# Second-layer weight loads issued behind the last transposes of the first attention, with bound and bias split exchanged

## The chip, the cores and the metric

The kernel runs on all 8 cores of one Trainium2 chip. The cores don't exchange anything: each computes its own two tiles of 128 rows of the result and repeats the work that these need. The time is the device time of the slowest core, in microseconds. A core has five engines with instruction streams of their own: PE (matmuls), DVE (vector), ACT (activations), POOL (general) and SP (here it only issues DMAs, all from one queue).

## What is computed

Two transformer layers, each an attention and a feed-forward part with residual and layer norm, on `x` of 2 x 1024 x 128 with 16 heads of 64:

```python
x = L0_attn_x
x = _layernorm(x + _L0_attn_ref(x, wq, wk, wv, wo))          # causal softmax attention
x = _layernorm(x + _L0_ffn_ref(x, weight_q, weight_scale, bias))   # one int8-quantised matmul
x = _layernorm(x + _L1_attn_ref(x, Wqkv_w, Wqkv_b, Wo_w, Wo_b, ghost))  # causal, ghost term in the sum
x = _layernorm(x + _L1_ffn_ref(x, w1, w2, h1, h2, w3))       # silu gate, two gelu layers, 512 wide

# the attention of the first layer
q, k, v = (proj(wq), proj(wk), proj(wv))
scores = jnp.einsum('bhqd,bhkd->bhqk', q, k) * scale
probs = jax.nn.softmax(jnp.where(causal, scores, -jnp.inf), axis=-1)
out = jnp.einsum('bhqk,bhkd->bhqd', probs, v)
return jnp.einsum('bse,he->bsh', out, wo)
```

## The kernel before

Every engine walks through one list of steps, `PLAN`, and takes from it what is its own. The order within an engine is thus the order of the list; across engines only semaphores order the work.

The first attention is computed for all 1024 rows of a batch. It has 32 rounds (`ROUNDS`), numbered n = 0 to 31, four per pair of heads. A round takes two tiles of queries, a BIG one and a LITTLE one, for the two heads e = 0, 1 of its pair. PE makes the scores (`scores`, L806), DVE masks and negates them with the row maximum (L1121), ACT takes the exponentials twice, as a 16-bit high part (`hl_job`, L992) and in 32 bits (`p_job`, L994), DVE makes the high part of the LITTLE tile (L1256), and POOL subtracts high from full to make the low part (L609, four pieces per round). Then SP transposes high and low together by DMA, one DMA_TRANSPOSE of 128 x 2304 16-bit elements per head and round (`pT_job<-hl_job`, L525), and PE multiplies the result with the values three rounds later (`values`, L813 to L815), DVE dividing by the sums (L1149, L1150). In the plan the step `("hi", n)` is the one that issues the two transposes of round n. It stands one round late, so `("hi", 30)` lies in round 31 and `("hi", 31)` at the start of the output. `hl_job` has three slots per head, so ACT's first exponential of round 31 waits for the transposes of round 28.

Then comes the output of the first attention, in four parts of two row tiles each (`output(0, part)`). A part is six items: four of PE transposes of the attention output (`oT`, L654 on PE), evacuated by ACT and DVE (L908, L1078), and two projections of 32 matmuls in all (`proj`, L736), evacuated by DVE (L1083). The parts 0 to 2 are preceded by the values of rounds 29, 30 and 31. Each has one small extra step between its two projections. Before the change these are:

- part 0: `("bounds", 1)`. DVE takes the largest magnitude of the second layer's value weights in `w_vo` (L1199, L1206), after waiting for their load. POOL later reduces it over the partitions (L579), at the step `("scale", 1)`.
- part 1: `("bias_parts",)`. ACT copies the value bias into a rounded high part (L1007), DVE makes the two halves that a matmul later adds (L1265, L1266).
- part 2: `("scale", 1)`. DVE turns the reduced bound into the scale of the second layer's values (L1212 to L1217).

Part 2 ends with the PE transposes of the value weights (`wv`, reads `w_vo`) and the first two joined weights (`a`, reads `w_qk2`), part 3 with the other joined ones. After that follow layer norm, the quantised layer, layer norm, the second attention (16 heads, DMA transposes `pT_two`, L542), the feed-forward weights and layers.

The loads in question are `load_values(1)`, 512 KB into `w_vo`, and two of 512 KB each into `w_qk2`. `w_vo` held the first layer's output weights until PE had transposed them (items `wo`, the second in round 30), and SP waits for that. The trace shows `w_qk2` under the name `w_qk`.

Of the kernel before, what the change touches and what calls it, by code (L numbers as in the profile page):

```python
# [194 lines left out]
def output(layer, part=0):  # L195

    oT = lambda t: [("item", "oT", (layer, t, 0), "A", OUT_RING), ("item", "oT", (layer, t, 1), "D", OUT_RING)]
    if layer:
        return oT(0) + oT(1) + [("item", "proj", (1, t), "D", OUT_RING) for t in range(QT)]
    first, second = DONE_ORDER[2 * part:2 * part + 2]  # L200
    steps = oT(first) + oT(second)
    steps.append(("item", "proj", (0, first), "D", OUT_RING))
    steps += {0: [("bounds", 1)], 1: [("bias_parts",)], 2: [("scale", 1)]}.get(part, [])
    steps.append(("item", "proj", (0, second), "D", OUT_RING))
    if part == 2:
        steps += [("item", "wv", (1, j), "AD", OUT_RING) for j in range(2)] + joined_weights()[:2]
    if part == 3:
        steps += joined_weights()[2:]
    return steps
# [25 lines left out]
def layers_kernel(nc, a, out):  # L235
    with ExitStack() as ctx:
# [225 lines left out]
        def _(sp):  # L462
# [36 lines left out]
            for step in PLAN:  # L499
                if step[0] in ("item", "now"):  # L500
# [10 lines left out]
                        sp.wait_ge(tops_ready, w[0] + 1)  # L511
                        load(w_vo[:, :, :], w_of[w[0]][3].rearrange("h (c e) -> h c e", c=TB), wo_in)
                    if kind == "wo" and w == (0, 1):
                        sp.wait_ge(filled, c.item)
                        load_values(1)
                        for i in range(2):
                            load(w_qk2[:, i, :, :], w_of[1][i].rearrange("(c p) e -> p c e", p=P), qk2_in)
                elif step[0] == "hi":
                    _, n = step
                    for e in range(2):  # L520

                        sp.wait_ge(lo_pool, count_of(n, LITTLE, e))
                        if n >= 3:
                            sp.wait_ge(av_done, 2 * (n - 3) + e + 1)
                        sp.dma_start(pT_job[:, 3 * e + n % 3, :, :], hl_of(n, e), transpose=True).then_inc(turned_of(n, e), 16)  # L525
                elif step == ("heads", 0):
                    sp.wait_ge(consts, CONSTS)
                    for i, name in enumerate(("w1_s", "w2_s", "h1_s", "h2_s")):
                        load(s_col[:, i, :], a[f"L1_ffn_{name}"].rearrange("(c p) -> p c", p=P), column_w, scattered=True)

                    bq = bias[0:E].rearrange("(c u p) -> u p c", u=2, p=D)
                    for u in range(2):
                        load(bq_nat[u * D:(u + 1) * D, :, u], bq[u], column_w, scattered=True)
                elif step[0] in ("exp2", "cast2"):

                    if step[0] == "exp2" and step[2] == 1:
                        continue
                    h, m = step[1], 0 if step[0] == "exp2" else 1
                    sp.wait_ge(pl_done, 2 * h + m + 1)
                    if h >= 3:  # L540
                        sp.wait_ge(av_done, FIRST_JOBS + 3 * (h - 3) + (2 if m == 0 else 3))
                    sp.dma_start(pT_two[:, h % 3, TURNED[m], :], hl_two[:, h % 2, BOTH[m]],  # L542
                                 transpose=True).then_inc(turned_two[m][h % 2], 16)
                elif step[0] == "norm2":

                    sp.wait_ge(x_dve, 2)
                    sp.wait_ge(x_act, 2)
                    for name, rows, cols in SIZES:
                        load(nat[name][:, :, :], a[f"L1_ffn_{name}_w"].rearrange("(r p) f -> p r f", p=P), ffn_w)
# [818 lines left out]
```

## Time and profile before

| | us |
|---|---|
| median of 3 runs | 436.45 (434.85 to 437.1) |
| the profiled execution | 437.41 |
| its span, slowest core (core 7) | 435.6 |
| spans of cores 0 to 7 | 430.0, 428.6, 432.2, 429.3, 433.6, 434.5, 431.9, 435.6 |

| engine, core 7 | busy us | share of the span |
|---|---|---|
| PE | 335.8 | 77% |
| DVE | 297.4 | 68% |
| ACT | 284.8 | 65% |
| POOL | 224.0 | 51% |
| SP's queue of DMAs | | 72.7% of 16 engines |

No engine is busy all the time, so the shares are averages over stages with different limits. What a change in one stage is worth has to be read from that stage: which engine waits there, and for what. The stage of this change runs from about 205 to 262 us: rounds 28 to 31 and the output of the first attention. Its times below count from the start of the span on core 7. "Clock" is the share of 2.4 GHz that TensorE was granted; 0.50 is 1.2 GHz. A DMA share is the mean over the core's 16 DMA engines. A row of SP's queue tells how long an issue took; the landing time goes from issue to the semaphore.

### The profile page before, as it was taken

How to read it: one execution, taken by the hardware profiler on the slowest of the kernel's cores; microseconds unless marked ns; L12 is line 12 of the kernel's file. 1: busy time of each engine (PE TensorE's matmuls, PEld its weight loads, DVE VectorE, ACT ScalarE, POOL GpSimd, SP SyncE). 2: the span in 40 equal slices, each digit the busy share in tenths (PEclk: the TensorE clock that was granted, in tenths of full speed). 3: DMA queues.
4: the chain of work that ended last, by engine and by line, in shares of the span. 5: the costliest groups of instructions: out<-in, count | busy, mean ns of one | idle time of the engine just before them, and what ended most of it. 6: DMA issues, size and time to landing. Idle time of an engine off the chain costs nothing.

```text
span 435.6 us, 10388 instructions; the slowest of 8 cores (428.6 to 435.6 us)
## 1 busy us (share of the span) xinstructions
PE 335.8 (77%) x3833; PEld 270.3 (62%) x3833; DVE 297.4 (68%) x786; ACT 284.8 (65%) x416; POOL 224.0 (51%) x187
## 2 busy tenths in 40 slices
PE   3677888878889879897549991175999999769583
PEld 2455666656667666676449991154776667568583
DVE  1687799958788978897715657855677777626542
ACT  2579699968989999997722143337677778516332
POOL 3018687874988987999930302004366667620000
PEclk9988899989999999998958995559899999858898
DMA  6424799999999999999998010082488878930000
GB/s 159 78 63 108 122 194 202 181 205 214 166 217 179 187 218 230 220 219 201 214 232 163 2 50 0 1 255 61 97 148 151 149 138 175 184 79 0 2 0 12
DMA packets 214385, 59.62 MB, mean 137 GB/s; under 512 B 203712, under 2 KB 212800, under 8 KB 214336
## 3 DMA queue, kind: packets, MB, share of 16 engines
q1 hardware_dynamic: 214336, 58.96, 72.7%
q8 instruction: 31, 0.51, 0.6%
q14 instruction: 18, 0.15, 0.1%
HBM read 8.48 MB, written 0.13 MB: 20 GB/s over the span
## 4 chain that ended last, share of the span: by engine, by line
PE 31%; DVE 19%; ACT 19%; DMA 13%; issue 10%; POOL 7%; DVEq 0%; SPq 0%; POOLq 0%; ACTq 0%
DMA pT_job<-hl_job 10%; POOL hl_job L609 5%; PE big L806 5%; ACT p_job L994 4%; ACT hl_two L1003 3%; ACT probs L1004 3%; ACT hl_job L992 3%; PE big L654 3%; DVE p_job L1121 3%; PE small L736 3%; ACT v_all L908 3%; DVE probs L1135 2%; DMA pT_two<-hl_two 2%; PE big L736 2%; PE small L648 2%
## 5 line engine op out<-in xcount | busy, mean ns | idle before, releaser
L609 POOL TENSOR_TENSOR hl_job<-p_job,hl_job 128x128 f16<-128x128 f32 (+7 forms) x128 | 160.4, 1288 | 40.1 <-DVE hl_job L1256 20.8
L994 ACT ACTIVATE p_job<-p_job,neg_max 128x128 f32<-128x128 f32 (+7 forms) x128 | 92.0, 763 | 0.8 <-DVE neg_max L1121 0.8
L622 POOL TENSOR_TENSOR hl_two<-probs,hl_two 128x1024 f16<-128x1024 f32 (+1 forms) x32 | 52.6, 1653 | 62.6 <-ACT probs L1004 30.9
L813 PE MATMUL av<-v_all,pT_job 128*128 128x65 f16 x576 | 61.6, 196 | 17.7 <-DMA pT_job<-hl_job 17.7
L813 PEld LDWEIGHTS av<-v_all,pT_job 128*128 128x128 f16 x576 | 53.8, 98 | 30.9 <-issue 28.8
L1121 DVE CUSTOM_DVE_ANT_0 p_job<-big,mask 128x1024 f32<-128x1024 f32 (+3 forms) x64 | 64.7, 1018 | 11.7 <-PE big L806 11.1
L992 ACT ACTIVATE hl_job<-p_job,neg_max 128x1024 f16<-128x1024 f32 (+3 forms) x64 | 62.9, 983 | 13.1 <-DMA pT_job<-hl_job 6.8
L814 PE MATMUL av<-v_all,pT_job 128*128 128x64 f16 x576 | 61.4, 197 | 0.0
L815 PE MATMUL av<-v_all,pT_job 128*128 128x65 f16 x576 | 61.2, 195 | 0.0
L815 PEld LDWEIGHTS av<-v_all,pT_job 128*128 128x128 f16 x576 | 54.5, 101 | 0.0
L814 PEld LDWEIGHTS av<-v_all,pT_job 128*128 128x128 f16 x576 | 54.3, 99 | 0.2
L1074 DVE SCALAR_TENSOR_TENSOR v_all<-av,v_scale,v_all 128x512 f16<-128x512 f32 x24 | 17.6, 749 | 23.8 <-ACT v_all L908 23.8
L1004 ACT ACTIVATE probs<-probs,neg_max 128x1024 f32<-128x1024 f32 (+1 forms) x32 | 29.1, 923 | 0.0
L1121 DVE CUSTOM_DVE_ANT_0 p_job<-small,mask 128x128 f32<-128x128 f32 (+3 forms) x64 | 28.6, 483 | 0.4 <-PE small L806 0.4
L806 PE MATMUL small<-k_lo,q_hi 64*128 64x256 f32 (+2 forms) x64 | 13.7, 413 | 18.8 <-DVE k_lo L1036 5.9
L813 PE MATMUL av<-v_all,pT_two 128*128 128x65 f16 x192 | 23.3, 204 | 6.3 <-DMA pT_two<-hl_two 4.3
L1256 DVE TENSOR_REDUCE hl_job<-p_job 128x128 f16<-128x128 f32 (+3 forms) x64 | 28.0, 478 | 0.0
L813 PEld LDWEIGHTS av<-v_all,pT_two 128*128 128x128 f16 x192 | 18.8, 103 | 12.1 <-issue 8.1
L1003 ACT ACTIVATE hl_two<-probs,neg_max 128x1024 f16<-128x1024 f32 x16 | 18.4, 1149 | 9.6 <-DVE neg_max L1135 5.3
L1135 DVE CUSTOM_DVE_ANT_0 probs<-big,slot_mask 128x1024 f32<-128x1024 f32 x16 | 19.5, 1218 | 6.6 <-PE big L650 6.6
L806 PE MATMUL big<-k_lo,q_hi 64*128 64x512 f32 (+2 forms) x128 | 22.2, 426 | 1.6 <-DVE q_lo L1036 1.6
L814 PE MATMUL av<-v_all,pT_two 128*128 128x64 f16 x192 | 23.1, 204 | 0.0
(321 smaller groups left out, 885.0 us busy)
## 6 DMA issues: line engine op xcount, KB each, us to landing
h_nat<-in_L_ffn_h_w SPq DMA_DIRECT2D x2, 1024.0 KB, 9.9
pT_job<-hl_job SPq DMA_TRANSPOSE x64, 5.0
w_qk<-in_L_attn_Wqkv_w SPq DMA_DIRECT2D x2, 512.0 KB, 8.4
w_nat<-in_L_ffn_w_w SPq DMA_DIRECT2D x3, 256.0 KB, 5.9
x_tok<-in_x SPq DMA_DIRECT2D x2, 256.0 KB, 3.9
w_qk<-in_L_attn_wq SPq DMA_DIRECT2D x8, 64.0 KB, 3.2
w_qk<-in_L_attn_wk SPq DMA_DIRECT2D x8, 64.0 KB, 4.0
w_vo<-in_L_attn_wv SPq DMA_DIRECT2D x1, 512.0 KB, 6.5
```

The costliest lines, as they stand in the source:

```text
L609: nc.gpsimd.tensor_tensor(hl_of(n, e)[:, WIDTH + columns.start:WIDTH + columns.stop], p_of(n, e)[:, columns], hl_of(n, e)[:, columns], ALU ...
L622: nc.gpsimd.tensor_tensor(part_of(h, m, 1), probs[:, h % 2, SLOT_KEYS[m]], part_of(h, m, 0), ALU.subtract).then_inc(pl_done, 1)
L806: last = mm((big, small)[size][e][:, lo:lo + cols], wq[side][r, m * P:(m + 1) * P], wk[side][r, lo:lo + cols], start=first, stop=final)
L813: mm(out, ph, v[:, 0:D + 1], start=start, stop=False)
L814: mm(out[:, 0:D], ph, v[:, D + 2:VW], start=False, stop=False)
L815: return mm(out, pl, v[:, 0:D + 1], start=False, stop=stop)
L992: nc.scalar.activation(hl_of(n, e)[:, columns], place, ACT.Exp, scale=-1.0, bias=bias).then_inc(hi_act, 1)
L994: nc.scalar.activation(place, place, ACT.Exp, scale=-1.0, bias=bias).then_inc(exp_done, 1)
L1003: nc.scalar.activation(part_of(h, 0, 0), place, ACT.Exp, scale=-1.0, bias=bias).then_inc(ph_act, 1)
L1004: nc.scalar.activation(place, place, ACT.Exp, scale=-1.0, bias=bias).then_inc(exp_done, 1)
L1121: nc.vector.tensor_tensor_reduce(out=p_of(n, e)[:, columns], in0=(big, small)[size][e][:, 0:keys], in1=mask[:, S - keys:S], scale=-SCALE, ...
L1135: nc.vector.tensor_tensor_reduce(out=probs[:, h % 2, SLOT_KEYS[m]], in0=(big, small)[m][h % 2][:, :], in1=masked, scale=-SCALE, scalar=-MA ...
```

## The change

The three loads move within SP's stream, and two of the small steps of the output swap places. The loads were issued in round 30, at the item `wo (0, 1)`, ahead of the transposes of rounds 29, 30 and 31. Now SP only remembers the item's number there, and issues them behind both transposes of round 31, with the same wait for `filled`. The step `bounds`, which needs `w_vo`, goes from part 0 to part 1 of the output, and `bias_parts` from part 1 to part 0.

```diff
@@ output(layer, part)
-    steps += {0: [("bounds", 1)], 1: [("bias_parts",)], 2: [("scale", 1)]}.get(part, [])
+    steps += {0: [("bias_parts",)], 1: [("bounds", 1)], 2: [("scale", 1)]}.get(part, [])
@@ SP
                     if kind == "wo" and w == (0, 1):
-                        sp.wait_ge(filled, c.item)
-                        load_values(1)
-                        for i in range(2):
-                            load(w_qk2[:, i, :, :], w_of[1][i].rearrange("(c p) e -> p c e", p=P), qk2_in)
+                        turned_wo = c.item
...
                         sp.dma_start(pT_job[:, 3 * e + n % 3, :, :], hl_of(n, e), transpose=True).then_inc(turned_of(n, e), 16)
+                    if n == ROUNDS - 1:
+
+                        sp.wait_ge(filled, turned_wo)
+                        load_values(1)
+                        for i in range(2):
+                            load(w_qk2[:, i, :, :], w_of[1][i].rearrange("(c p) e -> p c e", p=P), qk2_in)
```

SP's stream from the last load of the first layer's pair weights on, before (L466 is the helper `load`; `in_L1_attn_Wqkv_w` holds the second layer's query, key and value weights):

```order
L466 DMA w_qk<-in_L0_attn_wk 128x128
L525 DMA_TRANSPOSE pT_job<-hl_job 128x18x128 x44
L466 DMA w_vo<-in_L1_attn_Wqkv_w 128x8x128
L466 DMA w_qk2<-in_L1_attn_Wqkv_w 128x8x128 x2
L525 DMA_TRANSPOSE pT_job<-hl_job 128x18x128 x6
L466 DMA w_vo<-in_L1_attn_Wo_w 128x1024
```

The same place after (the line of the transposes is L522 there):

```order
L466 DMA w_qk<-in_L0_attn_wk 128x128
L522 DMA_TRANSPOSE pT_job<-hl_job 128x18x128 x50
L466 DMA w_vo<-in_L1_attn_Wqkv_w 128x8x128
L466 DMA w_qk2<-in_L1_attn_Wqkv_w 128x8x128 x2
L466 DMA w_vo<-in_L1_attn_Wo_w 128x1024
```

The last six transposes, two each of rounds 29, 30 and 31, now stand ahead of the three loads.

DVE's stream in parts 0 and 1 of the output, before, from the extra step of part 0 to that of part 1 (`tops` are the bounds, `q_hi<-q_lo` and `q_hi<-bv_bc,q_lo` the bias halves, which reuse the buffers of the queries):

```order
L1199 MEMSET tops 128x1
L1206 TENSOR_REDUCE tops<-w_vo 128x1
L1083 SCALAR_TENSOR_TENSOR z_tok<-small,v_scale,x_tok 128x128
L1088 BN_STATS bn<-z_tok 128x6
L1149 RECIPROCAL l_inv<-av 128x4
L1150 TENSOR_TENSOR o_first<-av,l_inv 128x2x128
L1078 COPY oT<-big 128x512 x2
L1083 SCALAR_TENSOR_TENSOR z_tok<-small,v_scale,x_tok 128x128
L1088 BN_STATS bn<-z_tok 128x6
L1265 COPY q_hi<-q_lo 64x1024
L1266 TENSOR_TENSOR q_hi<-bv_bc,q_lo 64x1024
```

The same rows after (lines are 3 higher):

```order
L1268 COPY q_hi<-q_lo 64x1024
L1269 TENSOR_TENSOR q_hi<-bv_bc,q_lo 64x1024
L1086 SCALAR_TENSOR_TENSOR z_tok<-small,v_scale,x_tok 128x128
L1091 BN_STATS bn<-z_tok 128x6
L1152 RECIPROCAL l_inv<-av 128x4
L1153 TENSOR_TENSOR o_first<-av,l_inv 128x2x128
L1081 COPY oT<-big 128x512 x2
L1086 SCALAR_TENSOR_TENSOR z_tok<-small,v_scale,x_tok 128x128
L1091 BN_STATS bn<-z_tok 128x6
L1202 MEMSET tops 128x1
L1209 TENSOR_REDUCE tops<-w_vo 128x1
```

The bound is one part later on DVE and the bias halves one part earlier; ACT's copy of the bias moves along with them. PE and POOL keep their order.

## Rows read from the trace of the kernel before

**Rows 1.** Windows, core 7: us; busy PE, PEld, DVE, ACT, POOL; clock; DMA share; GB/s.

```profile
214.00:217.00 3.00, 0.00 (x0) 0.00 (x0) 1.90 (x6) 0.78 (x2) 2.85 (x4) 1.00 0.88 210
...
220.00:231.00 11.00, 5.73 (x67) 5.63 (x68) 2.92 (x7) 1.50 (x3) 3.42 (x3) 0.50 1.18 226
...
236.00:250.00 14.00, 14.00 (x184) 13.57 (x180) 8.35 (x22) 3.33 (x5) 4.16 (x9) 1.00 0.06 14
```

**Rows 2.** Chain of work that ended last, 180 to 300 us: start, us, what.

```profile
209.44 8.61 DMA pT_job<-hl_job
...
222.53 4.24 DMA pT_job<-hl_job
...
228.54 3.10 PE big L654 x16
...
236.86 1.78 PE big L654 x16
```

**Rows 3.** Timeline of SP's queue: start, us, engine, line, what; windows from 206, 222.5.

```profile
205.88 5.90 SPq L525 DMA_TRANSPOSE pT_job<-hl_job  x2
211.84 0.56 SPq L466 DMA_DIRECT2D w_vo<-in_L_attn_Wqkv_w  x1
212.45 4.96 SPq L466 DMA_DIRECT2D w_qk<-in_L_attn_Wqkv_w  x2
217.52 17.68 SPq L525 DMA_TRANSPOSE pT_job<-hl_job  x6
...
222.53 12.67 SPq L525 DMA_TRANSPOSE pT_job<-hl_job  x5
```

**Rows 4.** Tile pT_job: issue ns min/median/max, starts; landing us, two windows.

```profile
L525 SPq DMA_TRANSPOSE pT_job<-hl_job x55: 1881/2403/4922, 38.7 to 203.5; - x55
...
DMA to landing us min/median/max: 4.1/5.0/7.1
...
L525 SPq DMA_TRANSPOSE pT_job<-hl_job x1: 4911/4911/4911, 217.5 to 217.5; - x1
...
DMA to landing us min/median/max: 7.0/7.0/7.0
```

**Rows 5.** Timeline of PE: first matmul of a wait; in brackets idle and releaser.

```profile
218.18 0.22 PE L813 MATMUL av<-v_all,pT_job 128*128 128x65 f16 x1 [4.21 <-DMA pT_job<-hl_job]
...
224.65 0.21 PE L813 MATMUL av<-v_all,pT_job 128*128 128x65 f16 x1 [4.83 <-DMA pT_job<-hl_job]
```

**Rows 6.** Timeline of POOL: first layer's all-reduce, low parts of rounds 29 to 31.

```profile
22.65 0.37 POOL L579 PARTITION_ALL_REDUCE tops_all<-tops  x1 [17.21 <-DVE tops L1206]
...
210.31 7.18 POOL L609 TENSOR_TENSOR hl_job<-p_job,hl_job 128x256 f16<-128x256 f32 x6
...
219.76 3.75 POOL L609 TENSOR_TENSOR hl_job<-p_job,hl_job 128x640 f16<-128x640 f32 x3 [2.26 <-ACT p_job L994]
```

**Rows 7.** Timeline of DVE: scale in the first layer, then output parts 0 to 2.

```profile
23.95 0.15 DVE L1212 TENSOR_TENSOR v_bound<-tops_all 128x1 f32<-128x1 f32 x1
...
233.74 1.22 DVE L1206 TENSOR_REDUCE tops<-w_vo 128x1 f32<-128x1024 f32 x1
...
236.89 0.18 DVE L1149 RECIPROCAL l_inv<-av 128x4 f32<-128x4 f32 x1 [1.09 <-PE av L815]
...
241.16 0.67 DVE L1265 CAST q_hi<-q_lo 64x1024 fp32r<-64x1024 f32 x1
...
243.12 0.35 DVE L1083 SCALAR_TENSOR_TENSOR z_tok<-small,v_scale,x_tok 128x128 f32<-128x128 f32 x1
...
244.12 0.18 DVE L1149 RECIPROCAL l_inv<-av 128x4 f32<-128x4 f32 x1 [0.45 <-PE av L815]
...
248.40 0.14 DVE L1212 TENSOR_TENSOR v_bound<-tops_all 128x1 f32<-128x1 f32 x1
```

**Rows 8.** The page's DMA issues: count, KB each, median us to landing.

```profile
h_nat<-in_L_ffn_h_w SPq DMA_DIRECT2D x2, 1024.0 KB, 9.9
...
w_vo<-in_L_attn_Wqkv_w SPq DMA_DIRECT2D x1, 512.0 KB, 7.4
```

## The prediction, made before the changed kernel ran

> **What bounds the kernel now.** I read the windows first, then the chain of waits around the end of the first attention, then SP's queue, the landing times, and the timelines of the engines that wait. The place is the hand-over from the first attention to its output projection, 210 to 250 us of core 7, the slowest core. The reader is to see three stretches in the windows [rows 1]. From 214 to 217 PE does nothing. From 220 to 231 it is busy 5.73 of 11.00 us at a clock of 0.50, with the DMA engines full (share 1.18). From 236 to 250 it is busy 14.00 of 14.00 at clock 1.00 with the DMA engines nearly empty (0.06). So PE starves while the DMA engines are full, and a little later the reverse holds.
>
> The chain [rows 2] goes through that place by a transpose: 4.24 us of DMA from 222.53, then the first group of output transposes on PE at 228.54. From there on it is PE's own work, with no transfer named any more. What delays PE is therefore what delays the transposes of round 29, and everything behind them slides as one block.
>
> SP's queue shows why [rows 3]. SP issues in order. The second transpose of round 28 leaves at 209.44 [rows 2], and its issue ends at 211.78. Then come the three loads, 0.56 and 4.96 us of issue, from 211.84 to 217.41. Only then, at 217.52, does the first transpose of round 29 leave, and the second at 222.53, since the first takes 4.91 us to issue and 7.0 to land, against medians of 2.40 and 5.0 in the 55 transposes from 38.7 to 203.5 us [rows 4]. The input of the first had been ready on POOL since 210.31 [rows 6]. PE waits 4.21 us for the second transpose of round 28 and 4.83 us for the first of round 29 [rows 5].
>
> A rule of the Trainium skill (DMA: Bandwidth & Descriptors, Queues, rings and completion order) says that on each engine a ring's descriptors are consumed in ring order; by that rule the loads' bytes have to pass before the transposes behind them, and the trace agrees: 7.0 us to land instead of 5.0 [rows 4].
>
> **The change part by part.**
>
> *The loads go behind the last six transposes.* Removed ahead of round 29: 5.57 us of SP (211.84 to 217.41, plus gaps: 5.68 to the next issue) and 2.5 us of stretched issue of the first transpose. In the new order the first transpose of round 29 leaves at 211.84, where the first load left. Its input is ready (210.31), and the next one's is one 256-wide piece of POOL later [rows 6]. At 2.40 us each the second leaves near 214.3, against 222.53: 8.2 us earlier. Its landing was 4.2 us, when the ring ahead was thin; in a full queue the median is 5.0, so I take 0.8 back. It lands at 219.3. From that landing to the block PE took 1.77 us (222.53 + 4.24 = 226.77, to 228.54), so the block starts at 221.1 instead of 228.54: **7.5 us earlier**.
>
> Bounds of this term: landings reach from 4.1 to 7.1 us in those 55, which is +0.9 to -2.1 on the 7.5; if the first one's issue stays at 4.9 us, another -2.5. So 2.9 to 8.4 us.
>
> *The transposes behind it.* Round 30 leaves near 216.7 and 219.1, round 31 near 221.5 and 223.9; the last issue ends at 226.3. Is round 31's input there? Before, POOL stood 2.26 us and went on at 219.76, because ScalarE waited for the slow landing of round 28, 8.61 us from 209.44 [rows 2, 6]. With a landing after 5.0 us (214.4) ScalarE does not wait, POOL goes on at 217.5 (210.31 + 7.18), and all three pieces left take 3.75 us, so both of round 31 are ready by 221.3, before 221.5. PE's part 1 began at 236.86 [rows 2], the values of round 30 some 1.8 us ahead of it (two heads at full clock take what one took at half). So PE wants round 30 near 235.1 - 8.0 = 227.1, and it lands at 224.1; round 31 a part later, and it lands at 228.9. Both are hidden.
>
> The same page of the Trainium skill (Latency and other measured facts) gives DMA transposes 261 GB/s; one here is 128 x 2304 two-byte elements, 0.59 MB, an estimate of 2.26 us by that page. The trace's 2.40 decides; by the page's figure the gain would be 0.1 us more.
>
> *The clock.* After PE's stop at 214 the clock fell, and the first output transposes ran at half of it: 3.10 us for 16, where the next 16 took 1.78 [rows 2]; the 1.77 us of the last values ran at 0.50 too, and half of it is 0.9. With gaps of under 1.5 us instead of 4.21 and 4.83, PE may hold 2.4 GHz. So 0 to 2.2 us more. PE is still idle for much of 214 to 219, as it was where the clock fell, so I take a value near the low end, **0.5**.
>
> *Bias split in the first part, bounds in the second.* DVE's bias pieces take 1.96 us (241.16 to 243.12), the bound 1.22 [rows 7]. In the first part DVE is therefore 0.7 us longer in one place; it waited 1.09 us for PE at its next normalisation, at 236.89 [rows 7], so nothing. ScalarE's copy ahead of the bias pieces falls where ScalarE otherwise waits. In the second part it is 0.7 us shorter, but the bound now needs the load.
>
> *The new wait: the bound needs the second layer's value weights.* Queued behind it on DVE are an evacuation, a normalisation and the copies that PE's next projection reads. The load leaves SP at 226.3 and by its landing of 7.4 us [rows 8], the nearest row, it is there at 233.7. DVE reaches the bound at 241.16 - 8.0 = 233.2. It waits 0.5, ends at 235.0, and the next evacuation was due at 243.12 - 8.0 = 235.1: free. DVE has another 0.45 us of idle behind it, at 244.12 [rows 7]. So the stall costs nothing up to a landing at 234.4 and about a us per us from there. If it took the 9.9 us of the two 1024 KB loads [rows 8], the value weights would be there at 236.2, a cost of 1.8. The joined loads leave 0.6 and 1.2 us later; even after 9.9 us they are there at 237.4, and PE reads them at the end of part 2, behind DVE's scale (248.40 - 8.0 = 240.4): hidden.
>
> *POOL's all-reduce* now starts about where it did (235), while its reader on DVE comes 8 us earlier: 240.4 instead of 248.40 [rows 7]. In the first layer DVE read the result at 23.95, with the reduction begun at 22.65 [rows 6, 7], so 1.3 us suffice and 5 are there: nothing.
>
> *Behind the block* all of the rest depends on it: layer norms, second attention, feed-forward. Nothing there starts by a transfer of its own that would be late, so the gain stays.
>
> **Sum.** 7.5 + 0.5 = 8.0. The profiled execution took 437.41 us (span 435.6), which gives 429.4; it lies 0.96 above the median, so against 436.45 it is **428.4**.
>
> **Rivals.**
> - *Slow pace.* The transposes are slow because the DMA engines are full anyway, not because of the loads: the first issue stays at 4.91 us and landings at 7. For it speaks the share of 1.18 from 220 to 231, after the loads had mostly gone. Against it, five transposes in 12.67 us (2.5 each) in the same stretch [rows 3]. Gain 8.0 - 2.5 - 2.0 = 3.5: 433.0.
> - *Loads late for the bound.* The wait moves from PE to DVE. For it: the value weights have 0.7 us of margin only. Against: the DMA engines have nothing else once the transposes are through. Landing after 9.9 us: 430.2; after 12 us, 432.3.
> - *The clock holds.* 7.5 + 2.2 = 9.7: 426.8. For it: gaps a third as long. Against it: three of them within 6 us.
> - *It does nothing that can be measured.* Another queue of work, say DVE's, is the real limit of the block, and PE's 11 us are only its shadow. Against it: PE is busy 14.00 of 14.00 from 236 to 250 and the chain is PE's. 436.4.
> - *Slower.* The bound's wait decides alone if the value weights land later than 234.4 + 8.0 = 242.4, that is 16.1 us after issue, since DVE holds every copy that PE's projections read. At 19 us it is 3 us slower: 439.4. The longest landing in the table is 9.9 [rows 8], so hardly.
>
> **How the numbers follow.** Forecast (426.5 to 430.5) 0.70; clock holds 0.08; loads late 0.08; slow pace 0.06; nothing 0.05; slower 0.03. Of the late and slow cases 0.01 ends within 0.5% (434.3 to 438.6), which is about what a measurement of this kernel can tell from no change. Hence faster 0.91, same 0.06, slower 0.03. The range takes in the forecast, the clock case and the nearer half of the two late ones: 426.0 to 431.8.
>
> **What would show it.** In the profile after: SP's transposes in one run without a gap from round 28 on, the second of round 29 near 214; PE's waits at the values of rounds 28 and 29 under 1.5 us each, together under 3; the block's first output transposes 7 to 8.5 us earlier than at 228.5; DVE's wait ahead of the bound below 1 us, and no wait ahead of the scale of the values; the chain without a load in it. A wait of PE on a transpose above 3 us shows the slow pace. DVE idle ahead of the bound for more than 1.5 us shows the late load. If the block starts early and the time is still above 432, something behind it gave the gain back, and I would be wrong about the rest sliding along.

## The result, and the profile after

The changed kernel took **431.52 us** (median of 6 runs, 429.13 to 432.84), beside 436.81 (6 runs, 434.85 to 437.92) for the kernel before. The ratio is **0.987 [0.983, 0.991]**: 5.3 us faster. The forecast was 428.4 with a range of 426.0 to 431.8, so the time lies in the range near its upper end, and the gain is two thirds of the 8.0 us of the sum. The profiled execution took 432.84 us, with a span of 431.1. No engine's busy time changed by more than 0.7 us (on core 3, now the slowest: PE 336.5 us, DVE 297.6, ACT 284.7, POOL 223.6); what changed is when the work runs. Here and in the experiments a median is over all executions of a kernel, while the ratio leaves out those that were slowed as a whole, so where the two differ, the ratio decides.

The spans of the cores, first of all. Each line gives a core's time from its first to its last instruction, and its mean clock.

```profile
core 0: 423.7 us, clock 0.907
...
core 3: 431.1 us, clock 0.906
...
core 7: 428.9 us, clock 0.909
```

Core 7 was the slowest before, at 435.6. It gained 6.7 us. The time of this execution, however, is set by core 3. So two questions are to be told apart: what happened on core 7, where the steps were worked out, and what a core is worth on the average.

**SP's queue on core 7** (start, us, what; three windows, from 211.9, 215 and 215.5), against [rows 3]:

```profile
212.09 15.32 SPq L522 DMA_TRANSPOSE pT_job<-hl_job  x6
...
215.41 12.01 SPq L522 DMA_TRANSPOSE pT_job<-hl_job  x5
227.47 0.56 SPq L466 DMA_DIRECT2D w_vo<-in_L_attn_Wqkv_w  x1
228.09 2.53 SPq L466 DMA_DIRECT2D w_qk<-in_L_attn_Wqkv_w  x2
243.78 0.34 SPq L466 DMA_DIRECT2D w_vo<-in_L_attn_Wo_w  x1
```

The last six transposes stand in one run, 15.32 us for the six, and the loads come behind them. The second transpose of round 29 leaves at 215.41 instead of 222.53. The one ahead of it shows why it is not the 214.3 of the prediction. Tile pT_job on core 7, in a window that holds this one issue (duration in ns, min, median and max), and its landing:

```profile
L522 SPq DMA_TRANSPOSE pT_job<-hl_job x1: 3219/3219/3219, 212.1 to 212.1; - x1
...
DMA to landing us min/median/max: 5.8/5.8/5.8
```

The issue took 3.22 us, not the 2.40 of [rows 4]. On core 3 the same one took longer still:

```profile
L522 SPq DMA_TRANSPOSE pT_job<-hl_job x1: 3935/3935/3935, 211.3 to 211.3; - x1
...
DMA to landing us min/median/max: 7.6/7.6/7.6
```

In their new place, with no transpose to follow, the three loads took 3.2 us from the first issue to the end of the third (227.47 to 230.62), against 5.6 in [rows 3].

**The chain of waits on core 7** (start, us, what), against [rows 2]:

```profile
203.58 5.62 DMA pT_job<-hl_job
...
215.41 4.43 DMA pT_job<-hl_job
...
221.62 3.23 PE big L657 x16
224.84 3.57 PE small L739 x32
230.06 1.78 PE big L657 x16
...
237.29 1.78 PE big L657 x16
```

The same transpose is still in the chain, but the block behind it begins at 221.62 instead of 228.54, 6.9 us earlier. The second part's output transposes follow at 230.06 and those of the third at 237.29.

**Windows on core 7** (columns as in [rows 1]):

```profile
213.00:216.00 3.00, 0.96 (x21) 0.55 (x19) 2.32 (x8) 1.60 (x3) 2.68 (x4) 1.00 1.21 143
216.00:219.00 3.00, 1.42 (x35) 1.32 (x32) 1.91 (x4) 2.21 (x4) 2.87 (x3) 0.77 1.25 249
221.40:224.00 2.60, 2.60 (x16) 2.60 (x14) 1.19 (x3) 0.60 (x1) 0.00 (x0) 0.50 1.01 230
229.00:243.00 14.00, 13.99 (x188) 13.57 (x185) 7.92 (x24) 2.39 (x4) 0.52 (x2) 1.00 0.40 113
```

PE's hole has shrunk, not gone: it is busy 2.38 of the 6.00 us from 213 to 219. The clock still falls to 0.50, and the first output transposes still run at it. From 229 on PE is full, as it was from 236 before, and the loads now lie there, under PE's work (DMA share 0.40 instead of 0.06).

**PE's waits and DVE at the bound, core 7.** Both views are timelines (start, us, what, and in brackets the idle time and its releaser).

```profile
215.48 0.19 PE L816 MATMUL av<-v_all,pT_job 128*128 128x65 f16 x1 [2.04 <-DMA pT_job<-hl_job]
...
218.05 0.21 PE L816 MATMUL av<-v_all,pT_job 128*128 128x65 f16 x1 [1.58 <-DMA pT_job<-hl_job]
```

```profile
234.37 1.22 DVE L1209 TENSOR_REDUCE tops<-w_vo 128x1 f32<-128x1024 f32 x1
...
237.32 0.18 DVE L1152 RECIPROCAL l_inv<-av 128x4 f32<-128x4 f32 x1 [1.09 <-PE av L818]
...
241.59 0.14 DVE L1215 TENSOR_TENSOR v_bound<-tops_all 128x1 f32<-128x1 f32 x1
```

Two waits of 2.04 and 1.58 us stand where 4.21 and 4.83 stood [rows 5]. The bound at 234.37 has no wait on this core, and the scale at 241.59 has none. Core 3 is another matter:

```profile
236.87 1.22 DVE L1209 TENSOR_REDUCE tops<-w_vo 128x1 f32<-128x1024 f32 x1 [2.19 <-DMA w_vo<-in_L_attn_Wqkv_w]
```

There the load left at 229.04 and took 7.8 us to land, and the bound stood for it.

**All eight cores.** For every profiled execution I read the same marks on the timelines of all eight cores. The means, in us, are the measure of the experiments below.

- *Second*: from SP's issue of the first load ahead of round 29 (of the first transpose of round 29, where no load stands there) to the issue of the second transpose of round 29.
- *A*: from the same point to the block's first output transposes on PE. It holds *Second*.
- *B*: from there to SP's load of the second output weights (`w_vo<-in_L_attn_Wo_w`), which leaves when PE has turned the value weights in part 2.
- *C*: from there to SP's store of the result.
- *PE waits*: PE's idle time ahead of the values, from the first mark to the block. *Bound*: DVE's wait for the value weights.

| kernel | Second | A | B | A + B | C | PE waits | Bound |
|---|---|---|---|---|---|---|---|
| before | 10.24 | 15.99 | 21.91 | 37.90 | 182.83 | 10.14 | 0 |
| after | 3.32 | 10.11 | 22.02 | 32.13 | 182.79 | 4.26 | 0.31 |
| e1_move_only | 3.58 | 10.20 | 29.72 | 39.93 | 182.64 | 4.07 | 7.65 |
| e2_swap_only | 10.15 | 15.96 | 22.07 | 38.04 | 182.47 | 9.63 | 0 |
| e3_joined_early | 5.91 | 11.97 | 21.60 | 33.58 | 182.77 | 5.60 | 0 |
| e4_after_joined_early | 3.14 | 10.38 | 21.86 | 32.24 | 182.78 | 4.49 | 0.31 |
| e5_values_last | 3.39 | 9.76 | 23.73 | 33.50 | 182.12 | 4.14 | 3.19 |
| e6_eighth | 5.21 | 11.26 | 22.03 | 33.28 | 182.38 | 5.54 | 0 |
| c1_two_ahead | 3.29 | 10.23 | 21.98 | 32.20 | 180.85 | 2.73 | 0 |
| c2_four_ahead | 3.15 | 11.00 | 23.06 | 34.06 | 179.22 | 2.20 | 0 |
| after_again | 3.57 | 10.12 | 21.96 | 32.08 | 182.97 | 4.31 | 0.48 |
| c1_again | 3.24 | 10.50 | 22.02 | 32.52 | 180.88 | 3.06 | 0 |
| c2_again | 3.25 | 13.06 | 21.78 | 34.85 | 179.53 | 2.63 | 0.07 |

The whole gain is in A, 5.9 us: the second transpose of round 29 leaves 6.9 earlier, and from there to the block it takes 6.79 instead of 5.75 (A less *Second*), which gives 1.0 back. B and C did not move. A plus B fell by 5.8 on the mean core and by 7.05 on core 7 (38.74 to 31.69).

### The profile page after: what moved, and what is told of

Same layout as the page of the kernel before. It is cut to its first block and busy times, and to the rows that moved or that the text cites. A ratio compares the mean times of both kernels' runs of the same rounds, so it can differ in the third digit from the quotient of the medians.

```text
span 431.1 us, 10388 instructions; the slowest of 8 cores (423.7 to 431.1 us)
## 1 busy us (share of the span) xinstructions
PE 336.5 (78%) x3833; PEld 270.9 (63%) x3833; DVE 297.6 (69%) x786; ACT 284.7 (66%) x416; POOL 223.6 (52%) x187
## 5 line engine op out<-in xcount | busy, mean ns | idle before, releaser
L1124 DVE CUSTOM_DVE_ANT_0 p_job<-big,mask 128x1024 f32<-128x1024 f32 (+3 forms) x64 | 64.7, 1019 | 11.9 <-PE big L809 11.3
```

What stands on the lines that cost most here:

```text
L1124: nc.vector.tensor_tensor_reduce(out=p_of(n, e)[:, columns], in0=(big, small)[size][e][:, 0:keys], in1=mask[:, S - keys:S], scale=-SCALE, ...
```

## The experiments

Two theories stood at the start. By the first, what the change saves is the bytes of the loads ahead of the transposes on the DMA engines, together with their issue on SP, and the swap on DVE only keeps the saving. By the rival the swap itself, or the mere order on SP's queue whatever the bytes, does part of it. The comparisons were made in three groups, each beside its own runs of the kernel before, so ratios are compared, not times.

### The loads moved, the bound left in the first part

```diff
@@ after
-    steps += {0: [("bias_parts",)], 1: [("bounds", 1)], 2: [("scale", 1)]}.get(part, [])
+    steps += {0: [("bounds", 1)], 1: [("bias_parts",)], 2: [("scale", 1)]}.get(part, [])
```

> The three loads go behind the last transposes, but the bound stays in part 0 and the bias split in part 1. My theory (the loads' bytes ahead of the transposes were the cost; the swap only gives them time): the output block starts as in the changed kernel (10.1 us after the first transpose of round 29 leaves, mean of the cores), but DVE then reaches the bound about 7 us before the value weights have landed. About 2 us of that is covered, as core 3 of the changed kernel showed (2.19 us of waiting there, 0.2 us lost), so some 5 us are lost and the time is about 436, near the kernel before (436.8). Rival (the swap is cosmetic, DVE has room): 431.5, as the changed kernel.

Measured: 441.82 us (438.09 to 447.35) beside 440.44, ratio 1.004 [0.999, 1.009]. The 5.8 us of A are there (10.20), and B has grown by 7.8. DVE's timeline on core 6 shows where:

```profile
228.43 0.06 DVE L1202 MEMSET tops<- 128x1 f32 x1
...
237.97 1.22 DVE L1209 TENSOR_REDUCE tops<-w_vo 128x1 f32<-128x1024 f32 x1 [9.48 <-DMA w_vo<-in_L_attn_Wqkv_w]
```

And so do the waits there (engine, tile and line, the releaser; us, times, longest), 215 to 260 us:

```profile
DVE tops L1209 <- DMA w_vo<-in_L_attn_Wqkv_w: 9.5, 1, 9.5
...
PE small L739 <- DVE oT L1081: 7.6, 1, 7.6
```

DVE reaches the bound long before the value weights land, and PE waits behind it for the copy `oT`. DVE waits 7.65 us on the mean core, and B is 7.7 longer (29.72 against 22.02): in the first part nothing covers them. I had expected a smaller loss than this. The move alone gives nothing; the exchange of the two steps is what lets it count.

### The exchange alone

```diff
@@ before
-    steps += {0: [("bounds", 1)], 1: [("bias_parts",)], 2: [("scale", 1)]}.get(part, [])
+    steps += {0: [("bias_parts",)], 1: [("bounds", 1)], 2: [("scale", 1)]}.get(part, [])
```

> Only bound and bias split swap places; the loads stay ahead of round 29. My theory: no change, 436.8 within 1 us, PE waits 8 to 9 us at the values of rounds 28 and 29 as before, no wait at the bound. Rival (the swap itself relieves DVE in part 0 or 1): a part of the 5.3 us gain, say 434 to 435.

Measured: 437.98 us (435.21 to 446.97) beside 440.44, ratio 0.996 [0.990, 1.002]; A + B is 38.04 against 37.90. By itself the exchange does nothing that can be seen; the interval leaves room for no more than 1%. SP's queue of core 7 is that of before:

```profile
207.74 0.56 SPq L466 DMA_DIRECT2D w_vo<-in_L_attn_Wqkv_w  x1
...
209.97 20.13 SPq L525 DMA_TRANSPOSE pT_job<-hl_job  x6
...
246.71 0.34 SPq L466 DMA_DIRECT2D w_vo<-in_L_attn_Wo_w  x1
```

and PE's waits for the transposes are too (11.9 us in all on that core):

```profile
PE av L813 <- DMA pT_job<-hl_job: 11.9, 5, 9.4
```

### Only a third of the bytes left in the way

In the kernel before, the two joined loads leave at the start of the first attention, and the value weights stay ahead of round 29.

```diff
@@ before, SP
                         load_values(1)
-                        for i in range(2):
-                            load(w_qk2[:, i, :, :], w_of[1][i].rearrange("(c p) e -> p c e", p=P), qk2_in)
...
                 elif step == ("heads", 0):
+                    for i in range(2):
+                        load(w_qk2[:, i, :, :], w_of[1][i].rearrange("(c p) e -> p c e", p=P), qk2_in)
                     sp.wait_ge(consts, CONSTS)
```

> From the kernel before: only the two loads of the joined weights (1 MB) leave their place ahead of round 29 and go to the start, before round 0; the value weights (0.5 MB) stay ahead of round 29, bound in part 0. Theory (cost by bytes): the gap between the two transposes around the loads and the next one shrinks by two thirds of the 6.9 us that the changed kernel saved there, 4.6 us, and the time falls to about 432.5. Rival A (a fixed stall for any load between transposes): only about 1 to 2 us saved, 435. Rival B (the megabyte costs as much at the start, where the first rounds wait for their weights): 436 to 437 in spite of a short hand-over.

Measured: 436.4 us (431.71 to 441.38), ratio 0.986 [0.974, 0.999]. In the profiled execution everything up to these rounds ran late (the load leaves at 212.9 on the mean core instead of 209.0), so only the distances from there are read. A + B is 33.58, 4.3 less than before, and *Second* is 5.91. SP's queue on core 7:

```profile
216.14 0.56 SPq L466 DMA_DIRECT2D w_vo<-in_L_attn_Wqkv_w  x1
216.79 19.64 SPq L523 DMA_TRANSPOSE pT_job<-hl_job  x6
...
250.31 0.33 SPq L466 DMA_DIRECT2D w_vo<-in_L_attn_Wo_w  x1
```

One load of 0.5 MB still costs 2.6 us of *Second* (5.91 against 3.32), where three of 1.5 MB cost 6.9. Most of the gain can be had without touching DVE's order at all.

### The same early loads in the changed kernel

```diff
@@ after, SP
                         load_values(1)
-                        for i in range(2):
-                            load(w_qk2[:, i, :, :], w_of[1][i].rearrange("(c p) e -> p c e", p=P), qk2_in)
                 elif step == ("heads", 0):
+                    for i in range(2):
+                        load(w_qk2[:, i, :, :], w_of[1][i].rearrange("(c p) e -> p c e", p=P), qk2_in)
```

> The changed kernel, with the joined weights (1 MB) loaded at the start, so that only the value weights follow the last transposes. Theory: the hand-over is as in the changed kernel (10.1 us from the first transpose of round 29 to the block), the value weights land sooner (4.4 to 5.5 us instead of 4.9 to 7.8) and no core waits at the bound: 431, at best 0.5 below the changed kernel, if the early megabyte is free. Rival (it isn't free at the start): 432 to 434.

Measured: 433.39 us (430.75 to 436.69), ratio 0.988 [0.978, 0.998]; A + B 32.24 against 32.13 for the changed kernel. A megabyte at the start of the first attention costs nothing that these marks show, and one less behind the transposes gives nothing: the joined loads are hidden where the change puts them.

### How late the value weights may be

```diff
@@ after, SP
                         sp.wait_ge(filled, turned_wo)
-                        load_values(1)
                         for i in range(2):
                             load(w_qk2[:, i, :, :], w_of[1][i].rearrange("(c p) e -> p c e", p=P), qk2_in)
+                        load_values(1)
```

> The changed kernel with the order of its three loads turned round: the two joined loads first, the value weights last. The value weights then land 3 to 4 us later, and DVE waits at the bound in part 1 by about that. If my statement of 1:1 from a landing near the block's start plus 13 us holds, the stretch from block to the next load of SP (22.0 us, mean of the cores) grows by about the wait, 3 us. What the runs so far suggest instead (a wait of 2.19 us on one core cost 0.2, one of 1.64 cost nothing): about 2.2 us are covered, so it grows by the wait less 2.2, about 1 us, and the time is within 1.5 us of the changed kernel's.

Measured: 434.78 us (431.5 to 439.64) beside 437.79, ratio 0.994 [0.990, 0.998]. DVE's wait at the bound is 3.19 us on the mean core, and B is 1.71 longer than in the changed kernel. The longest wait, on DVE's timeline of core 7:

```profile
234.48 1.22 DVE L1209 TENSOR_REDUCE tops<-w_vo 128x1 f32<-128x1024 f32 x1 [5.73 <-DMA w_vo<-in_L_attn_Wqkv_w]
...
241.12 0.35 DVE L1086 SCALAR_TENSOR_TENSOR z_tok<-small,v_scale,x_tok 128x128 f32<-128x128 f32 x1 [3.23 <-PE small L739]
```

The eight cores make a scale of it. Wait at the bound and B, core by core: 0.72 and 22.09; 1.95 and 22.14; 2.33 and 22.80; 3.10 and 23.01; 3.12 and 23.42; 4.14 and 23.86; 4.39 and 25.58; 5.73 and 26.96. Up to about 2 us of waiting B does not grow; from 2.33 to 5.73 it grows by 4.2 for 3.4. In the second part some 2 us are covered, and then it costs about a us per us, unevenly from core to core. The cover was put too small in the prediction. By the ratios (0.994 against 0.987, in different groups) this version lies about 3 us behind the changed kernel, where 1.5 at most had been expected.

### An eighth of the bytes, the same number of loads

The joined weights leave early, and the three loads ahead of round 29 stay, each with one of its eight slices. This kernel leaves out the other seven slices of the value weights, so its result is not the right one; it serves for the times alone.

```diff
@@ before, SP
-                        load_values(1)
+                        load(w_vo[:, 0:1, :], w_of[1][2].rearrange("(c p) e -> p c e", p=P)[:, 0:1, :], wv_in)
                         for i in range(2):
-                            load(w_qk2[:, i, :, :], w_of[1][i].rearrange("(c p) e -> p c e", p=P), qk2_in)
+                            load(w_qk2[:, i, 0:1, :], w_of[1][i].rearrange("(c p) e -> p c e", p=P)[:, 0:1, :], qk2_in)
...
                 elif step == ("heads", 0):
+                    for i in range(2):
+                        load(w_qk2[:, i, :, :], w_of[1][i].rearrange("(c p) e -> p c e", p=P), qk2_in)
...
@@ PE, kind "a"
-                    pe.wait_ge(qk2_in, 32)
+                    pe.wait_ge(qk2_in, 64)
```

> The kernel before, in which the joined weights are loaded at the start, and the three loads ahead of round 29 are kept as instructions but carry only an eighth of their bytes (0.19 MB in all). It leaves out the rest of the value weights of the second layer. Theory (bytes): from the first load to the second transpose of round 29 it takes 3.3 us as with no load in between, plus an eighth of 6.9 us, so 4.2 us, and PE waits about 4.5 us in all. Rival (three more instructions or descriptor starts in SP's queue are what costs): 1.2 us of issue is kept and each load stalls the ring, so 6 us or more, as with one full load (5.9).

Measured: 433.21 us (430.55 to 437.62), ratio 0.985 [0.978, 0.992]; *Second* 5.21, A + B 33.28. SP's queue on core 1:

```profile
207.64 0.56 SPq L466 DMA_DIRECT2D w_vo<-in_L_attn_Wqkv_w  x1
208.25 1.76 SPq L466 DMA_DIRECT2D w_qk<-in_L_attn_Wqkv_w  x2
210.11 15.16 SPq L525 DMA_TRANSPOSE pT_job<-hl_job  x6
```

Now there are four doses in *Second*: no load 3.32; three loads with 0.19 MB 5.21; one with 0.5 MB 5.91; three with 1.5 MB 10.24. The second and the fourth differ in bytes, and in step with them in the number of rows of 512 bytes, which these runs don't tell apart: 5.03 us for 1.31 MB (1 MB is 1024 KB here), **3.8 us per MB**. What is left of the 1.89 us is 1.17 for three loads, **0.4 us each**. These two figures give 5.6 for one load of 0.5 MB; 5.91 was measured, and the cores of one profile lie up to 2.5 us apart in these versions, so the smaller figure is rough. By them bytes make 5.8 of the 6.9 us, and the number of loads 1.2. I had expected 4.2 for this version, with too little for the loads as such.

### The loads on another engine's queue

```diff
@@ after, SP, behind round 31
-                        sp.wait_ge(filled, turned_wo)
-                        load_values(1)
-                        for i in range(2):
-                            load(w_qk2[:, i, :, :], w_of[1][i].rearrange("(c p) e -> p c e", p=P), qk2_in)
@@ ACT, behind its evacuation of the item wo (0, 1)
+                    if w == (0, 1):
+                        wqkv = a["L1_attn_Wqkv_w"]
+                        act.dma_start(w_vo[:, :, :], wqkv[2 * E:3 * E, :].rearrange("(c p) e -> p c e", p=P)).then_inc(wv_in, 16)
+                        for i in range(2):
+                            act.dma_start(w_qk2[:, i, :, :], wqkv[E * i:E * (i + 1), :].rearrange("(c p) e -> p c e", p=P)).then_inc(qk2_in, 16)
```

> Bound and bias split as in the changed kernel, but the three loads are issued from ACT's own queue, behind its copy of the output weights in round 30, so at about the time of the kernel before. Theory A (what costs is that the transposes stand behind the loads in one ring): nothing stands ahead of them, so PE's waits are as in the changed kernel, about 4.2 us, and the time is 431. Theory B (what costs is the loads' bytes on the 16 engines, in whatever ring): the engines are shared, so the transposes of rounds 28 to 30 are stretched while 1.5 MB pass, PE waits 7 to 10 us in all and the time is 435 to 437. I lean to B, with PE waits of 8 us.

Measured: 437.94 us (436.15 to 440.31) beside 436.12, ratio 1.003 [1.0005, 1.0056]. SP's queue is free of the loads, and still the whole gain is gone. ACT's timeline on core 7 (window from 207):

```profile
207.67 0.48 ACTq L937 DMA_DIRECT2D w_vo<-in_L_attn_Wqkv_w  x1
...
208.18 0.68 ACTq L939 DMA_DIRECT2D w_qk<-in_L_attn_Wqkv_w  x1
...
208.89 2.84 ACTq L939 DMA_DIRECT2D w_qk<-in_L_attn_Wqkv_w  x1
...
224.62 0.83 ACT L997 ACTIVATE hl_job<-p_job,neg_max 128x640 f16<-128x640 f32 x1 [5.35 <-DMA pT_job<-hl_job]
```

The waits of core 7 from 200 to 262 us:

```profile
PE av L813 <- DMA pT_job<-hl_job: 10.0, 5, 4.2
...
ACT hl_job L997 <- DMA pT_job<-hl_job: 7.3, 3, 5.4
```

And the second transpose of round 28, alone in a window of tile pT_job on core 7:

```profile
L522 SPq DMA_TRANSPOSE pT_job<-hl_job x1: 8077/8077/8077, 209.9 to 209.9; - x1
...
DMA to landing us min/median/max: 14.4/14.4/14.4
```

It took 8.08 us to issue and 14.4 to land beside the loads, where it took 2.35 and 8.61 in the kernel before ([rows 2]). PE waits 9.6 us for the transposes on the mean core (from ACT's first load to the block), against 10.1 before and 4.3 after. Two things differ besides the queue. The loads left 3.6 us earlier than before on the mean core (205.4 against 209.0), which no run takes apart from the queue, and their issues held ACT's stream for 4.0 us. The latter is not what PE waited for: on all eight cores SP issued the last ten transposes with 0.16 us between them at most, so its queue never stood for an input. The order on SP's ring is thus not needed for the stall: bytes that are in flight beside the transposes cost the whole gain on a queue of their own too.

The Trainium skill (DMA: Bandwidth & Descriptors, Issuing engines are not separate DMA queues) says that DMAs run on the same 16 engines whichever engine starts them, and that several issuers save only the time of the issue. By that rule a queue of their own for the loads brings the transposes nothing, and the trace agrees: 14.4 us to land, where it was 8.61 with the loads on SP's queue. Whether the rule that the prediction named, that a ring is consumed in order, adds anything here, no run shows.

### Work for PE in the hole

The joined weights are in place early in the version with early loads, and PE's hole is still there. So the products that make the second layer's joined weights (8 matmuls each in the trace, `joined_weights()`, in parts 2 and 3 of the output until now) can run in it. The first version puts two of them ahead of the values of round 29, the second four, two ahead of each head's values.

```diff
@@ first_heads, round 32, on top of the early joined loads
-                steps += [("hi", n - 1), ("drain", 0)]
-            steps += [("av", m, e) for e in range(2)] + [("norm1h", m)]
+                steps += [("hi", n - 1), ("drain", 0)] + joined_weights()[:2]
+                steps += [("av", m, 0)] + joined_weights()[2:2] + [("av", m, 1), ("norm1h", m)]
+            else:
+                steps += [("av", m, e) for e in range(2)] + [("norm1h", m)]
@@ output, part 2
-        steps += [("item", "wv", (1, j), "AD", OUT_RING) for j in range(2)] + joined_weights()[:2]
+        steps += [("item", "wv", (1, j), "AD", OUT_RING) for j in range(2)]
@@ ACT and DVE, kind "a"
+                    if w[0] == 0:
+                        act.wait_ge(lo_pool, 4 * ROUNDS)
```

(The second version has `[2:4]` in place of `[2:2]`, and `joined_weights()[4:]` in part 3. DVE gets the same wait as ACT: the products go to a place that POOL's last low parts still read.)

> A candidate: the changed kernel with the joined weights loaded at the start, and the first two products of joined weights (16 matmuls, 1.7 us at full clock) moved from part 2 of the output to ahead of the values of round 29, where PE still waits 2.3 us for a transpose. ACT and DVE first wait for POOL's last low part there, since the products' place is p_job's. Theory (PE is the bound from the block on, and has a hole ahead of it): the block starts at the same time within 0.5 us and the stretch behind it is 1.7 us shorter: 1.2 to 1.7 us less than the changed kernel. Rival (the evacuations on DVE, 1.4 us behind POOL's end, hold up the first normalisation and the copies of part 0): same as the changed kernel, or up to 1 us more.

> The same with all four products (3.4 us on PE) moved, two ahead of each head's values of round 29. The hole is 2.3 us and 0.3 us, so the block starts 0.8 to 1.5 us later, and DVE has 2.8 us of evacuations behind POOL's end. Theory: 0 to 1 us better than the changed kernel, worse than the one with two. Rival (evacuations are hidden): 2 us better than the changed kernel.

Measured beside 437.79: 429.6 us (428.27 to 441.18), ratio 0.978 [0.970, 0.985], for two; 428.46 (427.53 to 438.75), ratio 0.975 [0.969, 0.982], for four. The intervals overlap, so both were run again, beside the changed kernel on the same chip.

> The changed kernel once more, for a comparison on one chip with the candidates: 0.987 of the kernel before (0.983 to 0.991), the stretch from the first transpose of round 29 to SP's next load 32.1 us and from there to the end 182.8 us, means of the cores.

> The candidate with two joined products ahead of the values of round 29, once more: 1.9 us below the changed kernel on the same chip (stretch to SP's next load the same 32.2 us, the rest 180.9 instead of 182.8), a ratio to the kernel before of about 0.982. If the early load of the joined weights costs something, which the kernel with that change alone could not show, less.

> The candidate with four products ahead, once more: 34.1 us to SP's next load and 179.2 behind it, in sum 1.6 us below the changed kernel, 0.3 behind the one with two, which these rounds can hardly tell apart.

| beside 436.12 | median us | ratio |
|---|---|---|
| after_again | 433.9 (429.31 to 437.51) | 0.988 [0.984, 0.991] |
| c1_again | 428.04 (427.28 to 430.73) | 0.982 [0.979, 0.985] |
| c2_again | 430.67 (427.93 to 441.63) | 0.985 [0.981, 0.988] |

PE's timeline on core 5 with two products ahead, then with none (the changed kernel, the same chip):

```profile
213.79 0.21 PE L818 MATMUL av<-v_all,pT_job 128*128 128x65 f16 x1 [2.00 <-DMA pT_job<-hl_job]
...
215.36 3.09 PE L701 MATMUL big<-w_qk 64*128 64x128 f32 x16
...
221.04 1.07 PE L659 MATMUL big<-ident,o_first 128*128 128x128 f32 x8
```

```profile
216.31 0.21 PE L816 MATMUL av<-v_all,pT_job 128*128 128x65 f16 x1 [2.08 <-DMA pT_job<-hl_job]
...
219.64 2.33 PE L657 MATMUL big<-ident,o_first 128*128 128x128 f32 x16
```

The two products together (x16) take 3.09 us in the hole, at the clock of the second window in [rows 1]; in their old place they took 1.71 on this core. With both of them in the hole the block starts only 0.4 us later on the mean core (A 10.50 against 10.12), and C is 2.1 shorter (180.88 against 182.97), since part 2 has less to do. The marks give 1.65 us in all; the two ratios differ by 0.0055, or 2.4 us, with intervals that overlap between 0.984 and 0.985. With four products A grows (11.00 and 13.06 in the two profiles): the hole is overfull, and what C gains over two products A and B give back, and more. Four are no better than two, and their cores lie further apart. Two products, at 0.982 [0.979, 0.985], are the version I would keep: it beats the kernel before by 1.8%. That it is a little ahead of the changed one rests on the marks more than on the times.

## Why the prediction was right, and where it was off

The direction, the place and the mechanism were right: the loads held up the transposes of round 29, and PE with them. The sum was too large by 2.7 us: 8.0 against 5.3. The time, 431.52, lies above the band of 426.5 to 430.5 that was given 0.70, in the part of the range that was kept for the nearer half of the late and slow cases; it is inside the range because that part was taken in, not because one of those two rivals came true.

- **The second transpose of round 29 leaves near 214.3, at 2.40 us an issue.** Measured 215.41 on core 7; on the mean core it left 3.32 us behind its predecessor. This is the term that was mis-sized, by 0.9 us. The 2.40 was the median duration of one issue over the whole attention. Long ones are common there: of the 55 on core 7 before, 11 took over 3.2 us, and the mean was 2.69. At this place one issue took 3.22 us on core 7 and 3.94 on core 3, and 3.23 on the mean core. The six took 15.32 us together on core 7 (2.55 each) and 16.3 on the mean core (2.72 each), the first of them more than its share. So 2.7 in place of 2.40 would have mended a third of the 0.9; why this one issue is slower than the mean, no run shows.
- **Landing 5.0, then 1.77 to the block.** 4.43 and 1.78 on core 7, so the block began there at 221.62 where 221.1 was said, 6.9 us earlier instead of 7.5, and just short of the 7 to 8.5 that were to show it. In part that is luck: the transpose left 1.1 us later than said and landed 0.6 faster. On the mean core landing and values gave 1.0 back where 0.8 was put.
- **The core.** The sum was made on core 7, the slowest of the execution that was profiled before, whose *Second* was 10.69 us where the mean core had 10.24; so 0.45 of the gain belonged to that core in that execution alone. After the change it was 3.32 on both, and core 3 ended last at 431.1: its A + B was 33.28 against the mean of 32.13, with 2.19 us of waiting at the bound in it, and its C 184.27 against 182.79. That another core ends last is not the work of the change. In the 17 executions of the kernel before that stand beside `after_again`, seven of the eight cores were the slowest at least once. So the slowest core of one execution carries a delay of its own that a change does not take away, and a gain worked out on it overstates. That was not in the prediction at all.
- **The clock, 0.5 us of a possible 2.2.** It gave nothing: B is 22.02 against 21.91, the first 16 output transposes took 3.23 us at 0.50 where they took 3.10 before. PE had waits of 2.04 and 1.58 us and was busy 2.38 of 6.00 us, and the clock fell.
- **PE's waits under 1.5 us each and 3 together.** Missed: 2.04 and 1.58 on core 7, 4.3 together on the mean core. It goes with the slower pace. The sign of the slow case, one wait above 3 us, was met by a hair on core 4 (3.10); its first issue of round 29 took 2.49 us, so a pace of 4.91 as in that rival it was not.
- **Rounds 30 and 31 hidden; ScalarE's wait.** No wait of PE for them shows in the chain, and the last inputs on POOL were ready in time. The small premise that ScalarE would not wait for the landing of round 28 was wrong on core 7 (1.40 us); no loss from it shows, since POOL was done with round 31 at 220.7 and its first transpose left at 222.62.
- **The exchange costs nothing.** Right as far as it can be measured: alone it gives 0.996 [0.990, 1.002].
- **The bound's wait: free up to a landing at 234.4, about a us per us behind it.** On the mean core it waited 0.31, on core 7 not at all, and a wait below 1 us was said; on core 3 it was 2.19, above the 1.5 that was to show the late load. The cover was larger than put, about 2 us instead of 1, and the rival with the late load stays what it was, a small one: those 2.19 us cost 0.2 of B (22.23 against 22.02). How near the step was to losing everything is what the version without the exchange shows.
- **Behind the block everything slides along.** Right: C 182.79 against 182.83.

The sum once more, with measured terms of the mean core: 8.0, less 0.9 for the pace, 0.45 for core 7's own excess, 0.25 for landing and values, 0.5 for the clock and 0.1 in B, makes 5.8, which is what A + B shows (37.90 to 32.13). The kernel's median fell by 5.3. In the repeat the mean core's span fell from 431.95 to 426.05 us, by 5.9, and that of the slowest core from 434.56 to 428.97, by 5.6 (means of 17 and 3 executions). So the mean core's 5.8 comes again, and the 0.5 between it and 5.3 shrinks to 0.3; it is smaller than the intervals, and no cause of its own is shown.

## What to carry to other kernels

A load that nobody waits for is not free while small urgent transfers share the DMA engines with it: here each MB ahead of them on their queue held them up by 3.8 us, and every load by another 0.4, and on another engine's queue the same loads cost the whole gain as well. Move such bytes to where the DMA engines stand idle, and in the same step look for the first instruction on every engine that needs them and push it behind work that doesn't; half of such a change can be worth nothing. When the gain is worked out, take the pace of a full queue from the mean of its issues rather than from their median (2.69 us against 2.40 here), and take the gain from the mean of the cores rather than from the one that was slowest in one execution.

## What the runs showed of the hardware

- Loads issued by ScalarE disturbed SP's transposes as much as those issued by SP: PE's waits 9.6 us against 10.1 (4.3 without them). A transpose beside them took 14.4 us to land.
- Three loads of 0.19 MB in all still held the transposes up by 1.9 us; the cost of a load as such is about 0.4 us. A transpose moves 0.56 MB (of 1024 KB) in the 2.55 us of its spacing, 4.5 us per MB, so a load's 3.8 us per MB is of the same size.
- One issue of a transpose took 3.22 us on core 7 and 3.94 on core 3 at the same place in the program, with no load near it, where the median is 2.4. Such issues are not rare: 11 of 55 took over 3.2 us on core 7 before. What sets them is not known from these runs.
- PE's clock fell to 0.50 in the changed kernel although its two long waits had shrunk from 4.21 and 4.83 to 2.04 and 1.58 us.
